# A three-layer decoder block: x fetched a step ahead and other instruction orders in the first layer, pairs of batches in the third

## Chip, cores and metric

The kernel runs on one core of a Trainium2 chip. Its time is the device time of one execution in microseconds (us), the median over several runs. Engines are named as in the profile: PE is TensorE's matmul, PEld its weight load, DVE is VectorE, ACT is ScalarE, POOL is GpSimd, SP is SyncE, which here issues all DMAs.

## The reference

The input x has 16 batches of 256 rows of 512. Three layers follow one another, each with a residual and a layer norm without scale:

```
h = silu(conv4(x)); q, k = l2norm(h @ Wq), l2norm(h @ Wk); v = h @ Wv; beta = sigmoid(h @ Wb); g = h @ Wg   # 4 heads
per head, in chunks: U = solve(I + tril(beta k k^T, -1), beta v - beta k S); o = q S + tril(q k^T) U; S += k^T U
x = layernorm(x + (rmsnorm(o) * norm_w * silu(g)) @ Wo)             # first layer ("delta")
x = layernorm(x + cross_attention(x, ctx_512))                       # second layer ("cross"), 16 heads
x = layernorm(x + q16(q8(relu(x @ w1.T + b1)) @ q8(w2).T + q16(b2))) # third layer ("ffn"), 2048 wide
```

`q8` and `q16` round to an 8-bit and a 16-bit float format.

## The kernel before

`delta_layer`, `cross_layer` and `ffn_layer` run one after another; x1 and x2 lie in device memory between them. All matmuls that need full precision split both operands into a high part and the rest, and `three_pass` (L92 to L94) adds hi x hi, hi x lo and lo x hi. So most tiles come as pairs: ScalarE copies the high part (`h_hi`, `at_hi`, `xt_hi`), then VectorE or GpSimd subtracts (`h_lo`, `at_lo`, `xt_lo`).

Every engine runs a program of its own, in order. `Signal` counts what is done, `after(eng, signal, b, k)` lets an engine wait until the k-th event of batch b is there, `back=n` means n batches earlier. A layer is a loop over batches; a step's order is written out by hand, one `step` function per engine.

**First layer.** One chunk is 128 rows, two to a batch (index c). A step of batch b also does the front half of batch nb = b + 1 (keys, Gram matrices, inverse of the 16x16 diagonal blocks), the front of mb_ = b + 2 (convolution, silu, key projection) and the back of pb = b - 1 (output projection, residual, layer norm); `ahead` and `behind` say which of these batches exist. The threads that matter here:

- Convolution: SP loads `xt` (`load_xt`); ScalarE multiplies the first tap (`convolve_first`, L617), VectorE adds three more (`convolve`, L798), ScalarE does `silu_of` and `silu_high` (L627, writes `h_hi`), GpSimd `h_low` (L1016, writes `h_lo`). TensorE's `project_k` reads both.
- Keys: ScalarE `squares`, VectorE `norms_of`, GpSimd `norm_scales`, VectorE `normalize` (L813, writes `kq`), TensorE `transpose_kq` and `gram` (L384), ScalarE `copy_gram`, VectorE `causal_part`.
- Inverse: SP sends the diagonal blocks of the Gram matrices to memory and back so that a block lies in a row (`blocks_apart`); VectorE inverts them in 15 steps (`substitute`, L840 and L843); SP sends `inv` out (L300) and reads it back as `xc` (L302, `blocks_back`); ScalarE `spread_16` (L676, L677), VectorE `turn_16` (L849, writes `y16`), TensorE `merge_xe` (L397). Then `merge_xex`, `quads_z`, `quads_y`, `half_z`, `half_y` double the inverse's size to 128, with copies by ScalarE (`copy_merge`), VectorE (`blocks_32`, `below_32`) and GpSimd (`widen_16`, `place_32`) between them.
- Output: `u_first`, `state`, `key_state`, `u_second`, `output_first` (L498), `output_second` on TensorE, with `copy_state`, `rest_of_v` on VectorE and `copy_u`, `out_square` on ScalarE between; `out_norm` and `gate` on VectorE, `out_scales` on GpSimd. A step later `transpose_att`, `att_high`, `att_low` (L893), `project_out`, then `residual`, `row_scales`, `normed`, and SP's `store`.

In SP's step, `load_xt(plus(b, 2), par)` comes first, then `blocks_apart`, `load_xn` (L283, which waits for the whole `residual` of b - 1), `blocks_back`, `store`. In ScalarE's step, `spread_16(nb)` comes last, so the next step's `squares` and `convolve_first` stand behind it. In VectorE's step, `normalize(nb, 1)` stands behind the first `convolve`.

**Third layer.** A step is one batch of 256 rows. TensorE: `up` makes 16 tiles of 128 hidden units by 256 rows, two to a PSUM bank, with 12 matmuls each; `transpose_x` (L1880) turns the next batch's x; `down` (L1910) makes two results of 128 rows by 512. ScalarE and VectorE take every other tile out of PSUM as 8-bit floats (`hidden`), ScalarE and VectorE split x (`x_high` L1936, `x_low` L1980), VectorE does `residual` and `normed`, GpSimd the scale.

Of the kernel before, what the change touches and what calls it, by code (L numbers as in the profile page):

```python
# [4 lines left out]
F32 = mybir.dt.float32  # L5
# [49 lines left out]
def batch_pairs(eng, step):  # L55


    with eng.Fori(0, B // 2 - 1) as it:
        step((it, 0), 0, 2)
        step((it, 1), 1, 2)  # L60
    step((B // 2 - 1, 0), 0, 1)
    step((B // 2 - 1, 1), 1, 0)


def steps(eng, step):


    step((0, 0), 0, 2, False)
    step((0, 1), 1, 2, True)
    with eng.Fori(1, B // 2 - 1) as it:  # L70
        step((it, 0), 0, 2, True)
        step((it, 1), 1, 2, True)
    step((B // 2 - 1, 0), 0, 1, True)
    step((B // 2 - 1, 1), 1, 0, True)
# [22 lines left out]
def delta_layer(nc, io):  # L97

    ctx = ExitStack()
    with ctx:  # L100
# [138 lines left out]

        def nth(b, n=1):  # L240
# [18 lines left out]
        def _(sp):  # L259
# [72 lines left out]
            steps(sp, step)  # L332
# [5 lines left out]
        def _(pe):  # L338
# [211 lines left out]
            def step(b, par, ahead, behind):  # L550
# [48 lines left out]
            steps(pe, step)  # L599
# [8 lines left out]
        def _(act):  # L608
# [126 lines left out]
            spread_16(b0)  # L735

            def step(b, par, ahead, behind):
# [3 lines left out]
                if ahead > 1:  # L741
                    convolve_first(mb_, par)
                copy_v(b, par, 0)
# [1370 lines left out]
```

## Time and profile before

| what | us |
|---|---|
| median of 3 runs | 1973.94 (1966.79 to 1975.92) |
| the profiled execution, its own time | 1970.26 |
| its span, first to last instruction | 1967.6 |
| PE busy | 1763.2 (90%) |
| DVE busy | 1118.2 (57%) |
| ACT busy | 666.0 (34%) |
| POOL busy | 400.1 (20%) |

The mean granted clock of TensorE is 0.954 of full speed. Matmuls overlap and their ends are modelled, so a busy PE is not PE at its peak. The first layer ends about 801 us after the start, the third begins at 1452.

### The profile page before, as it was taken

Reading aid. Unit: us, or ns where it says so; the run is one execution under the profiler, and the core shown is the slowest. Engines: PE = TensorE matmul, PEld = TensorE weight load, DVE = VectorE, ACT = ScalarE, POOL = GpSimd, SP = SyncE. Lnnn points to the kernel's source line nnn. Section 1 sums busy time; section 2 is a strip of 40 time slices with the busy share of each in tenths; the row PEclk is TensorE's granted clock in tenths of the full one; section 3 lists DMA queues with packets and bytes.
Section 4 is the critical chain, followed back from the end, with each engine's and each line's share of the span. In section 5 each row is a group of like instructions: output and inputs, shape, how many; then the busy total and the mean of one; then the engine's idle time right before and its main releaser. Section 6 shows DMA issues by size and latency. Waiting matters only on the chain. (4 is left out here: it accounts for less than half of the span.)

```text
span 1967.6 us, 39960 instructions
## 1 busy us (share of the span) xinstructions
PE 1763.2 (90%) x13928; PEld 1455.0 (74%) x13928; DVE 1118.2 (57%) x2281; ACT 666.0 (34%) x1417; POOL 400.1 (20%) x618
## 2 busy tenths in 40 slices
PE   2798888898888899589999999999959999999998
PEld 2587677777776777567777777777648889898896
DVE  4565566666666654447777777777643333323333
ACT  4343344343344442234354354354332111111111
POOL 1222233333233331212122122122100000000000
PEclk7798999999999998789999999999879999999999
DMA  4001111111111110453454454454251101101010
GB/s 148 8 18 39 39 38 38 47 53 47 40 38 38 38 28 27 134 137 101 117 149 103 119 143 107 123 135 112 62 172 66 43 21 43 42 22 43 21 43 22
DMA packets 164434, 135.96 MB, mean 69 GB/s; under 512 B 64576, under 2 KB 134400, under 8 KB 164352
## 3 DMA queue, kind: packets, MB, share of 16 engines
q1 hardware_dynamic: 164352, 135.02, 25.0%
q14 instruction: 49, 0.40, 0.1%
q8 instruction: 33, 0.54, 0.1%
HBM read 56.78 MB, written 27.33 MB: 43 GB/s over the span
## 5 line engine op out<-in xcount | busy, mean ns | idle before, releaser
L92 PE MATMUL f_bank<-f_xt_hi,f_w 128*128 128x256 f32 x1024 | 292.3, 285 | 1.8 <-DVE f_xt_lo L1980 1.8
L94 PE MATMUL f_bank<-f_xt_hi,f_w 128*128 128x256 f32 x1024 | 290.3, 284 | 0.0
L93 PE MATMUL f_bank<-f_xt_lo,f_w 128*128 128x256 f32 x1024 | 288.6, 282 | 0.0
L1990 DVE TENSOR_SCALAR f_hq<-f_bank,f_b 128x256 fp8e4<-128x256 f32 x128 | 61.8, 483 | 253.0 <-ACT f_hq L1946 252.0
L92 PEld LDWEIGHTS f_bank<-f_xt_hi,f_w 128*128 128x128 f32 x1024 | 193.9, 189 | 3.9 <-issue 2.1
L1946 ACT ACTIVATE f_hq<-f_bank,f_b 128x256 fp8e4<-128x256 f32 x128 | 60.5, 473 | 402.7 <-PE f_bank L94 402.7
L93 PEld LDWEIGHTS f_bank<-f_xt_lo,f_w 128*128 128x128 f32 x1024 | 194.6, 190 | 0.4
L94 PEld LDWEIGHTS f_bank<-f_xt_hi,f_w 128*128 128x128 f32 x1024 | 192.6, 188 | 0.0
L1622 DVE TENSOR_REDUCE c_mx<-c_bank 128x2 f32<-128x512 f32 x256 | 165.2, 686 | 35.9 <-PE c_bank L1372 35.9
L1537 ACT ACTIVATE c_pt<-c_bank 128x512 f32<-128x512 f32 x256 | 132.2, 614 | 90.3 <-PE c_bank L1389 90.3
L1637 DVE RECIPROCAL c_rec<-c_bank 128x256 f32<-128x256 f32 x64 | 112.5, 1758 | 54.1 <-PE c_bank L1405 52.5
L1910 PE MATMUL f_bank<-f_w,f_hq 128*128 128x512 fp8e4 x512 | 113.1, 379 | 1.4 <-DVE f_w L2031 1.4
L2051 POOL TENSOR_SCALAR f_va<-f_mv 128x1 f32<-128x1 f32 x32 | 7.9, 247 | 484.7 <-DVE f_mv L2006 484.7
L798 DVE SCALAR_TENSOR_TENSOR d_acc<-d_xt,d_taps,d_acc 128x256 f32<-128x256 f32 x192 | 85.6, 507 | 32.8 <-ACT d_acc L617 32.8
L1372 PE MATMUL c_bank<-c_kst,c_qst 96*128 96x256 f32 x512 | 97.5, 307 | 6.7 <-DVE c_mx L1622 4.2
L1910 PEld LDWEIGHTS f_bank<-f_w,f_hq 128*128 128x128 fp8e4 x512 | 49.9, 98 | 58.5 <-issue 1.6
L1389 PEld LDWEIGHTS c_bank<-c_qst,c_kst 98*128 98x128 f32 x512 | 69.4, 193 | 31.4 <-ACT c_pt L1537 24.6
L1389 PE MATMUL c_bank<-c_qst,c_kst 98*128 98x256 f32 x512 | 88.8, 305 | 4.3 <-DMA c_qst<-c_m_lo 3.9
L1372 PEld LDWEIGHTS c_bank<-c_kst,c_qst 96*128 96x128 f32 x512 | 76.1, 199 | 21.1 <-DVE c_mx L1622 18.7
L92 PE MATMUL d_bank<-d_w_o,d_at_hi 128*128 128x512 f32 x128 | 62.6, 489 | 29.6 <-DVE d_at_lo L893 29.6
L843 DVE TENSOR_TENSOR d_inv<-d_inv,d_prod 64x15 f32<-64x15 f32 (+7 forms) x240 | 75.2, 313 | 8.2
L384 PE MATMUL d_bank<-d_kqt 64*128 64x256 f32 x256 | 40.5, 439 | 43.2 <-DVE d_kq L813 41.7
(222 smaller groups left out, 4292.1 us busy)
## 6 DMA issues: line engine op xcount, KB each, us to landing
c_kst<-c_k_hi SPq DMA_DIRECT2D x128, 128.0 KB, 2.4
c_qst<-c_q_hi SPq DMA_DIRECT2D x128, 128.0 KB, 3.4
d_xt<-in_xt SPq DMA_DIRECT2D x16, 518.0 KB, 4.6
d_xn<-in_x SPq DMA_DIRECT2D x16, 512.0 KB, 3.4
x_scratch<-d_x SPq DMA_DIRECT2D x16, 512.0 KB, 3.2
c_xr<-x_scratch SPq DMA_DIRECT2D x16, 512.0 KB, 5.4
c_kst<-c_k_lo SPq DMA_DIRECT2D x64, 128.0 KB, 2.4
c_qst<-c_q_lo SPq DMA_DIRECT2D x64, 128.0 KB, 3.3
```

What stands on the lines that cost most here:

```text
L92: pe.matmul(out, lhi, rhi, start=first, stop=False)
L93: pe.matmul(out, lhi, rlo, start=False, stop=False)
L94: return pe.matmul(out, llo, rhi, start=False, stop=last)
L798: dve.scalar_tensor_tensor(acc[:, k, :], xt[par][:, k, t:t + L], taps[:, k, t:t + 1], acc[:, k, :], ALU.mult, ALU.add).then_inc(conv.sem, 1)
L843: dve.tensor_tensor(inv[:, i + 1:SB, 0:i + 1], inv[:, i + 1:SB, 0:i + 1], prod[:, i + 1:SB, 0:i + 1], ALU.add)\
L1372: last = pe.matmul(bank[2 + h % 2][:, c * L:(c + 1) * L], qst[par][0:STACK, h, c * P:(c + 1) * P], kst[par][0:STACK, h, :], start=True, st ...
L1389: last = pe.matmul(bank[h % GH][:, c * L:(c + 1) * L], kst[par][0:FULL, h, c * P:(c + 1) * P], qst[par][0:FULL, h, :], start=True, stop=True)
L1537: act.activation(pt[:, h % SLOTS, :], bank[h % GH][:, :], ACT.Exp, scale=SCALE).then_inc(exps.sem, 1)
L1622: dve.tensor_reduce(mx[:, :, h:h + 1].rearrange("p c o -> p (c o)"), bank[2 + h % 2][:, :].rearrange("p (c n) -> p c n", c=NC), AX.X, ALU. ...
L1637: dve.reciprocal(rec[:, :], bk_[:, L:2 * L]).then_inc(recs.sem, 1)
L1910: last = pe.matmul(bank[4 + c][:, :], hq[:, par, m, c * P:(c + 1) * P], w2[:, m, :], start=m == 0, stop=m == MT - 1)
L1990: dve.tensor_scalar(hq[:, par, m, :], bank[j % 4][:, L:2 * L], b1[:, m:m + 1], 0.0, ALU.add, ALU.max, saturate=False)\
```

## The change

First layer. SP fetches `xt` three batches ahead instead of two, after `blocks_apart` instead of first; a step function of its own (`delta_steps`) unrolls the last four steps for that. PE: `transpose_att` moves from behind `half_z` to behind `quads_z` and `quads_y`, the four pieces of `project_out` move up by one place, `project_k(mb_, par, 0, 0)` moves ahead of `u_second`. ACT: `spread_16` moves from a step's end to the next step, behind `squares` and `convolve_first`; `att_high` and `silu_high` move up, `silu_of` down. DVE: `norms_of(nb, 1)` and `normalize(nb, 1)` move up, `att_low` moves up, `residual`, `normed` and `out_norm` change places. POOL: `h_low` moves ahead of `row_scales`.

Third layer. A step is two batches: `up` makes 16 tiles of 128 by 512, one to a bank, `transpose_x` and the split of x run twice a step, `down` makes four results over two banks. `hq` and `y` are no longer doubled.

```diff
+        def delta_steps(eng, step):
+            step((0, 0), 0, 3, False)
+            step((0, 1), 1, 3, True)
+            with eng.Fori(1, B // 2 - 2) as it:
+                step((it, 0), 0, 3, True)
+                step((it, 1), 1, 3, True)
+            for n in range(B - 4, B):
+                step((n // 2, n % 2), n % 2, min(3, B - 1 - n), True)
...
@@ SP
-                if ahead > 1 and behind:
-                    load_xt(plus(b, 2), par)
                 if ahead:
                     blocks_apart(plus(b, 1), 1 - par)
+                if ahead > 2:
+                    load_xt(plus(b, 3), 1 - par)
                 if behind and ahead:
                     load_xn(plus(b, 1), 1 - par)
@@ PE
                 quads_z(b, par)
+                if behind:
+                    transpose_att(pb, 0, keys)
                 project_v(b, par, 1, 1, first, (sgs, b, 1))
                 quads_y(b)
+                if behind:
+                    transpose_att(pb, 1)
                 project_v(b, par, 1, 1, rest)
                 half_z(b, par)
                 if behind:
-                    transpose_att(pb, 0, keys)
-                    transpose_att(pb, 1)
+                    project_out(pb, 0, 0, keys)
                 half_y(b)
                 if behind:
-                    project_out(pb, 0, 0, keys)
+                    project_out(pb, 0, 1)
                 u_first(b, par)
                 if behind:
-                    project_out(pb, 0, 1)
+                    project_out(pb, 1, 0, keys)
                 state(b, par)
                 if behind:
-                    project_out(pb, 1, 0, keys)
+                    project_out(pb, 1, 1)
                 key_state(b, par)
-                if behind:
-                    project_out(pb, 1, 1)
+                if ahead > 1:
+                    project_k(mb_, par, 0, 0, (at_los, b, 1, 1) if behind else (kqts, nb))
                 u_second(b, par)
                 output_first(b, par)
                 if ahead > 1:
-                    project_k(mb_, par, 0, 0, (at_los, b, 1, 1) if behind else (kqts, nb))
                     project_k(mb_, par, 0, 1, (sgs, b))
@@ ACT
-            spread_16(b0)
...
                 if ahead > 1:
                     convolve_first(mb_, par)
+                spread_16(b)
                 copy_v(b, par, 0)
...
+                if behind:
+                    att_high(pb, 0)
                 copy_v(b, par, 1)
-                if ahead > 1:
-                    silu_of(mb_)
...
+                if behind:
+                    att_high(pb, 1)
+                if ahead > 1:
+                    silu_of(mb_)
                 gate_silu(b, par, 1)
                 copy_merge(b, HALF_Z, z3[:, :, :], part(5, slice(0, HALF), HALF), -1.0)
-                if behind:
-                    att_high(pb, 0)
-                copy_merge(b, HALF_Y, y_full[0:HALF, :, HALF:P], part(6, slice(0, HALF), HALF))
-                if behind:
-                    att_high(pb, 1)
-                copy_u(b, 1, u[:, 0, :], bank[4][:, :])
                 if ahead > 1:
                     silu_high(mb_, par)
+                copy_merge(b, HALF_Y, y_full[0:HALF, :, HALF:P], part(6, slice(0, HALF), HALF))
+                copy_u(b, 1, u[:, 0, :], bank[4][:, :])
...
                 out_square(b, 1)
-                if ahead:
-                    spread_16(nb)
@@ DVE
                     normalize(nb, np_, 0)
+                    norms_of(nb, 1)
                 if behind:
                     gate(pb, np_, 1)
-                if ahead:
-                    norms_of(nb, 1)
                 turn_16(b)
+                if ahead:
+                    normalize(nb, np_, 1)
                 if ahead > 1:
                     convolve(mb_, par, 1)
-                if ahead:
-                    normalize(nb, np_, 1)
-                if ahead > 1:
                     convolve(mb_, par, 2)
...
-                below_32(b)
-                if ahead:
-                    substitute(nb, 0, 5)
                 if behind:
                     att_low(pb, 0)
-                if ahead:
-                    substitute(nb, 5, 7)
+                below_32(b)
                 if behind:
                     att_low(pb, 1)
                 if ahead:
-                    substitute(nb, 7, 10)
+                    substitute(nb, 0, 8)
                 copy_state(b)
                 if behind:
                     residual(pb, np_, 0)
                 rest_of_v(b, par)
                 if ahead:
-                    substitute(nb, 10, SB - 1)
+                    substitute(nb, 8, SB - 1)
+                out_norm(b, 0)
                 if behind:
                     residual(pb, np_, 1)
+                if ahead > 1:
+                    norms_of(mb_, 0)
+                gate(b, par, 0)
+                if behind:
                     normed(pb, np_, 0)
-                out_norm(b, 0)
+                out_norm(b, 1)
                 if behind:
                     normed(pb, np_, 1)
-                gate(b, par, 0)
-                if ahead > 1:
-                    norms_of(mb_, 0)
-                out_norm(b, 1)
@@ POOL
-                if behind:
-                    row_scales(plus(b, -1), 0)
                 if ahead > 1:
                     h_low(mb_, par)
                 if behind:
+                    row_scales(plus(b, -1), 0)
+                out_scales(b, 0)
+                if behind:
                     row_scales(plus(b, -1), 1)
-                out_scales(b, 0)
@@ ffn_layer
+    N = 2 * L
...
-        hq = sb("hq", [P, 2, MT, L], F8)
+        hq = sb("hq", [P, MT, N], F8)
...
+                for m in range(MT):
+                    pe.wait_ge(w_los, m * PIECES // MT + 1)
+                    after(pe, hq_v if m % 2 else hq_s, b, (m - 4) % MT // 2 + 1, 0 if m >= 4 else 1)
+                    for k in range(KT):
+                        last = three_pass(pe, bank[m % 4][:, :],
+                                          (w1[0][:, k, m * P:(m + 1) * P], w1[1][:, k, m * P:(m + 1) * P]),
+                                          (xt_hi[:, k, :], xt_lo[:, k, :]), k == 0, k == KT - 1)
...
             def step(b, par, ahead):
                 up(b)
                 if ahead:
-                    transpose_x(plus(b, 1), 1 - par)
+                    transpose_x(plus(b, 1), 1 - par, 0)
                 pe.wait_ge(w2_q, PIECES)
-                down(b, par)
+                down(b, 0)
+                if ahead:
+                    transpose_x(plus(b, 1), 1 - par, 1)
+                for n in range(1, OUTS):
+                    down(b, n)
```

## Rows read from the trace of the kernel before

**Rows 1.** Busy by stretch: time, us, PE, PEld, DVE, ACT, POOL, granted clock, DMA.

```profile
400.00:500.00 100.00, 86.05 (x696) 70.42 (x695) 65.69 (x171) 42.76 (x98) 32.56 (x52) 0.98 0.15 38
...
1500.00:1600.00 100.00, 100.00 (x761) 88.92 (x760) 34.67 (x67) 15.31 (x33) 5.63 (x14) 1.00 0.12 42
```

**Rows 2.** Waits of PE from 100 to 780 us: total, times, longest.

```profile
PE d_bank L384 <- DVE d_kq L813: 39.6, 13, 4.5
PE d_bank L92 <- DVE d_at_lo L893: 29.6, 14, 3.4
```

**Rows 3.** Timeline of PE, first layer: start, duration, what, idle time before it.

```profile
71.44 1.23 PE L384 MATMUL d_bank<-d_kqt 64*128 64x256 f32 x8 [2.13 <-DVE d_kq L813]
...
640.47 1.13 PE L384 MATMUL d_bank<-d_kqt 64*128 64x256 f32 x8 [2.97 <-DVE d_kq L813]
...
657.54 0.49 PE L92 MATMUL d_bank<-d_w_o,d_at_hi 128*128 128x512 f32 x1 [1.95 <-DVE d_at_lo L893]
...
668.37 0.39 PE L92 MATMUL d_bank<-d_w_kb,d_h_hi 128*128 128x260 f32 x1 [0.58 <-POOL d_h_lo L1016]
...
685.10 1.13 PE L384 MATMUL d_bank<-d_kqt 64*128 64x256 f32 x8 [2.21 <-DVE d_kq L813]
```

**Rows 4.** Timeline of ACT, silu_high, first and last of 14 in steps 0 to 13.

```profile
90.45 1.05 ACT L627 ACTIVATE d_h_hi<-d_acc 128x1024 fp32r<-128x1024 f32 x1
...
705.25 1.05 ACT L627 ACTIVATE d_h_hi<-d_acc 128x1024 fp32r<-128x1024 f32 x1
```

**Rows 5.** Timeline of ACT at one step's start.

```profile
441.60 0.40 ACT L676 ACTIVATE d_x<-d_xc,d_consts 128x128 f32<-128x128 f32 x1 [3.65 <-DMA d_xc<-inv_scratch]
...
446.23 1.70 ACT L617 ACTIVATE d_acc<-d_xt,d_taps 128x256 f32<-128x256 f32 x4 [3.33 <-DMA d_xt<-in_xt]
```

**Rows 6.** Timeline of DVE around the same step's start.

```profile
430.13 2.31 DVE L843 TENSOR_TENSOR d_inv<-d_inv,d_prod 64x48 f32<-64x48 f32 x1
...
447.97 2.14 DVE L798 SCALAR_TENSOR_TENSOR d_acc<-d_xt,d_taps,d_acc 128x256 f32<-128x256 f32 x4 [2.80 <-ACT d_acc L617]
450.03 0.74 DVE L813 TENSOR_TENSOR d_kq<-d_bank,d_rn 128x256 f32<-128x256 f32 x2
```

**Rows 7.** Timeline of POOL, h_low.

```profile
430.03 2.34 POOL L1016 TENSOR_TENSOR d_h_lo<-d_acc,d_h_hi 128x1024 fp32r<-128x1024 f32 x1
```

**Rows 8.** Timeline of SP's queue: start and duration of the issue.

```profile
435.57 0.41 SPq L283 DMA_DIRECT2D d_xn<-in_x  x1
436.23 0.47 SPq L300 DMA_DIRECT2D inv_scratch<-d_inv  x1
439.25 0.39 SPq L302 DMA_DIRECT2D d_xc<-inv_scratch  x1
```

**Rows 9.** Timeline of PE: output_first and the next step's merge_xe.

```profile
430.79 1.06 PE L498 MATMUL d_bank<-d_u,d_pt 128*128 128x128 f32 x8
...
446.13 0.64 PE L397 MATMUL d_bank<-d_e,d_y 128*32 128x128 f32 x16
```

**Rows 10.** Chain that ended last, third layer: transposes and down projection.

```profile
1521.80 0.87 PE f_bank L1880 x8
1522.67 6.91 PE f_bank L1910 x32
...
1922.37 0.87 PE f_bank L1880 x8
```

**Rows 11.** Timeline of PE, second layer: 512-column matmuls, first and last of 17.

```profile
1016.56 0.39 PE L93 MATMUL c_bank<-c_w_o,c_o_hi 128*128 128x512 f32 x1
...
1020.28 0.40 PE L94 MATMUL c_bank<-c_w_o,c_o_lo 128*128 128x512 f32 x1
```

**Rows 12.** Chain that ended last, start of the third layer.

```profile
1460.66 1.07 ACT f_w L1952
...
1462.89 1.29 DVE f_xt_lo L1980 x2
...
1464.42 0.55 PE f_bank L92
```

More of the change, by code:

```diff
@@ L330, in step @@
                     store(plus(b, -1), 1 - par)
-            steps(sp, step)
+            delta_steps(sp, step)
             store((B // 2 - 1, 1), 1)
@@ L597, in step @@
                     project_k(mb_, par, 1, 1, (y_s, b, 4, 1))
-            steps(pe, step)
+            delta_steps(pe, step)
             last_b = (B // 2 - 1, 1)
@@ L778, in step @@
                 out_square(b, 1)
-                if ahead:
-                    spread_16(nb)
-            steps(act, step)
+            delta_steps(act, step)
             for c in range(NC):
@@ L958, in step @@
                 if ahead > 1:
+                    convolve(mb_, par, 1)
                     convolve(mb_, par, 2)
@@ L1101, in step @@
                 out_scales(b, 1)
-            steps(pool, step)
+            delta_steps(pool, step)
             for c in range(NC):
@@ L1861, in step @@
                     load(plus(b, 2), par)
-                after(sp, o_s, b)
-                sp.dma_start(io["out"][index(b)].rearrange("(c p) d -> p c d", p=P), y[par][:, :, :]).then_inc(out_sent[par], 16)
-            batch_pairs(sp, step)
-            for par in range(2):
-                sp.wait_ge(out_sent[par], 16 * (B // 2 + 1))
+                for i in range(2):
+                    after(sp, o_s, b, NC * (i + 1))
+                    sp.dma_start(io["out"][index(b) * 2 + i].rearrange("(c p) d -> p c d", p=P), y[:, i, :, :]).then_inc(out_sent[i], 16)
+            batch_pairs(sp, step, B // 2)
+            for i in range(2):
+                sp.wait_ge(out_sent[i], 16 * (B // 2 + 1))
         @block.tensor
@@ L1899, in down @@
-            def down(b, par):
-                after(pe, hq_s, b, MT // 2 - 1)
-                after(pe, hq_v, b, MT // 2 - 1)
-                for c in range(NC):
-                    after(pe, fqs, b, c + 1, 1)
-                    stand_alone(pe)
-                    for m in range(MT):
-                        if c == 0 and m == MT - 2:
-                            after(pe, hq_s, b)
-                            after(pe, hq_v, b)
-                            stand_alone(pe)
-                        last = pe.matmul(bank[4 + c][:, :], hq[:, par, m, c * P:(c + 1) * P], w2[:, m, :],
-                                         start=m == 0, stop=m == MT - 1)
-                    last.then_inc(down_mm.sem, 1)
+                for m in range(MT):
[5 more added lines that the diff above has]
+                                          (xt_hi[:, k, :], xt_lo[:, k, :]), k == 0, k == KT - 1)
+                    last.then_inc(up_mm.sem, 1)
@@ new lines, in down @@
+            def down(b, n):
+                if n == 0:
+                    after(pe, hq_s, b, MT // 2 - 1)
+                    after(pe, hq_v, b, MT // 2 - 1)
+                if n >= 2:
+                    after(pe, fqs, b, n - 1)
+                else:
+                    after(pe, fqs, b, OUTS - 1 + n, 1)
+                stand_alone(pe)
+                for m in range(MT):
+                    if n == 0 and m == MT - 2:
+                        after(pe, hq_s, b)
+                        after(pe, hq_v, b)
+                        stand_alone(pe)
+                    last = pe.matmul(bank[4 + n % 2][:, :], hq[:, m, n * P:(n + 1) * P], w2[:, m, :],
+                                     start=m == 0, stop=m == MT - 1)
+                last.then_inc(down_mm.sem, 1)
@@ L1959, in step @@
             def step(b, par, ahead, behind):
-                for j in range(MT // 2):
-                    hidden(b, par, j)
-                    if not behind and j >= PIECES // 2:
-                        i = 2 * j - PIECES
+                for m in range(0, MT, 2):
+                    hidden(b, m)
+                    if not behind and m >= PIECES:
+                        i = m - PIECES
                         act.wait_ge(w2_in[i], 16)
@@ L1966, in step @@
                 if ahead:
-                    x_high(plus(b, 1))
-            steps(act, step)
+                    for i in range(2):
+                        x_high(plus(b, 1), i)
+            steps(act, step, B // 2)
         @block.vector
@@ L2025, in step @@
             def step(b, par, ahead, behind):
-                for j in range(MT // 2):
-                    hidden(b, par, j)
-                    if not behind and j >= PIECES // 2:
-                        i = 2 * j - PIECES + 1
+                for m in range(1, MT, 2):
+                    hidden(b, m)
+                    if not behind and m >= PIECES:
+                        i = m - PIECES
                         dve.wait_ge(w2_in[i], 16)
@@ L2032, in step @@
                 if ahead:
-                    x_low(plus(b, 1))
+                    x_low(plus(b, 1), 0)
                 residual(b, par, 0)
-                residual(b, par, 1)
-                normed(b, par, 0)
-                normed(b, par, 1)
-            steps(dve, step)
+                if ahead:
+                    x_low(plus(b, 1), 1)
+                for n in range(1, OUTS):
+                    residual(b, par, n)
+                    normed(b, n - 1)
+                normed(b, OUTS - 1)
+            steps(dve, step, B // 2)
         @block.gpsimd
```

186 lines of the change are left out of this document (92 added, 94 removed).

## The prediction

> **What bounds the kernel now.** I read the busy time by stretch first, because the program is three layers one after another, each with its own limit. In the third layer [rows 1], the second row, TensorE is busy all of the time at the full 2.4 GHz, with VectorE at a third: only the number and length of matmuls count there. In the first layer [rows 1], the first row, TensorE shows 86% and VectorE 66%, so something makes TensorE wait. The second layer is not edited; I leave it at its time.
>
> Next I read who makes TensorE wait in the first layer [rows 2]: the Gram matmuls (L384) wait 39.6 us for the normalized keys `d_kq`, the output projection (L92 from `d_at_hi`) 29.6 us for `d_at_lo`. Where they fall is in the timeline [rows 3]. From the Gram wait at 640.47 to the next at 685.10 is one step of 44.63 us, at full clock, and in it lie 1.95 us for `d_at_lo`, 0.58 us for `d_h_lo` and 2.21 us for `d_kq`: 4.74 us of waiting, so 39.9 us of TensorE work. That is the floor of a step if nothing is left out, and nothing is. The whole layer runs slower than this step: `silu_high` starts at 90.45 and, 13 steps later, at 705.25 [rows 4], 47.3 us a step. The other 2.7 us are longer `d_kq` waits and the clock: those 100 us stand at a mean granted clock of 0.98, so a part of them ran at the 1.2 GHz level. So a step can give back at most 47.3 - 39.9 = 7.4 us.
>
> **First layer, wait by wait.** *The keys.* `d_kq` at 450.03 comes behind a convolution that started at 447.97, after VectorE sat 2.80 us waiting for ScalarE's first tap [rows 6]; that tap started at 446.23 after 3.33 us for the DMA of `d_xt`, and ahead of it the `spread_16` of 441.60 had held ScalarE 3.65 us for the DMA of `d_xc` [rows 5]. The change cuts all three: x is fetched a step ahead, `squares` and the first tap no longer stand behind `spread_16`, and `normalize(nb, 1)` stands ahead of the convolutions. The squares then follow TensorE's `project_k` directly, some 2.3 us earlier, and VectorE needs 0.74 us for `d_kq` once GpSimd has the scale. I estimate `d_kq` about 1 us before the Gram matmuls. This wait goes; the convolutions that come later have until `silu_of`, more than 6 us on.
>
> *The attention.* `transpose_att` moves from behind `half_z` to behind `quads_z` and `quads_y`, `att_low` moves ahead of the substitution. Between the first transpose and `project_out` now stand two halves of `project_v`, `quads_y` and `half_z`, an estimated 4.6 us of TensorE work, against one ScalarE and one VectorE pass over 128x512, about 0.6 to 0.7 us each. The 1.95 us go.
>
> *`d_h_lo`.* `silu_high` moves ahead of `copy_u`, which waited for `u_first`, and `h_low` moves ahead of `row_scales`, which waited for the residual. GpSimd then starts it several us earlier, and the 0.58 us go, though its reader `project_k(mb_, 0, 0)` is itself moved ahead of `u_second`. What it costs: while `h_lo` ran for 2.34 us [rows 7] a VectorE sum over 48 elements that began 0.10 us later lasted 2.31 us [rows 6], near all of it. The Trainium skill states why, in "SBUF — State Buffer", section "SBUF: two separate sides": the port pair that VectorE and GpSimd share is an exclusive lock, and a VectorE instruction with two SBUF inputs blocks against a GpSimd one that reads SBUF. The trace agrees, 2.31 against 2.34 us. After the change this block falls into `substitute(nb, 0, 8)`, which must end before `copy_state`. I cost it at nothing, because VectorE waits there for TensorE's `state` anyway; if that cover is gone it is 2 us a step.
>
> *What is late next.* The tightest new chain is that of the inverse. SP issues `load_xn` ahead of the store of `inv`, and `load_xn` waits for `residual(pb, 1)`, which is now behind `out_norm(b, 0)`, thus behind `output_first(b)`. From the issue of `d_xn` at 435.57 over `d_inv` at 436.23 and `d_xc` at 439.25 [rows 8] to `spread_16` at 441.60 [rows 5] is 6.0 us. Ahead of it come a square, a reduction and a residual (0.6 + 0.7 + 1.7 us), behind it the spread and the 32x32 transpose (0.7 + 0.45), and about 1 us of semaphores: an estimated 10.5 us from the end of `output_first` to `y16`. TensorE needs `y16` in `merge_xe`. Today that is 431.85 to 446.13 = 14.3 us later [rows 9]; one `project_k` (1.5 us) moves out of the interval and the 0.58 us go, which leaves 12.2 us. So the chain fits with 1 to 2 us to spare. The other new wait, `u_second` for `rest_of_v`, is covered by the `project_k` now ahead of it. VectorE, in order, is busy 0.657 x 47.3 = 31 us a step and has 40 us. The xt load now follows the block loads in SP's queue, and half a step lies between it and its reader.
>
> The sum per step: 39.9 us, plus 0.4 us for one more change between kinds of matmul and for small waits (bounds: 0 from the floor, 2.2 if one wait as long as a `d_kq` wait of rows 3 stays). 47.3 - 40.3 = 7.0 us, times 13 steps: **91 us**. The first step and the last two I take at nothing: the first has a `d_kq` wait of 2.13 us [rows 3] to lose, the second to last another, while in the last the inverse comes relatively later; bounds +3 and -5.
>
> **Third layer.** Each three-pass product has 512 moving columns instead of 256, so 192 matmuls serve two batches instead of one. Before: the transposes start at 1521.80 and, 13 batches later, at 1922.37, a period of 30.81 us; 0.87 and 6.91 us are transposes and down projection [rows 10], so the 192 matmuls take 23.0 us, 0.120 us each. The length of a 512-column matmul of the same type with its own weight load is in the second layer at full clock: 16 intervals from 1016.56 to 1020.28 [rows 11] give 0.2325 us. Two of 0.120 against one of 0.2325: 0.0075 x 192 = 1.44 us a pair, 11.5 us over 8 pairs. Bounds: nothing if it is 0.240, and 37 us if it is as short as the down projection's 6.91 / 32 = 0.216; I take the row of the same type. The evictions double to 128x512, about 0.6 to 0.7 us [rows 12], against 2.8 us of TensorE for a tile; four banks cover them. Down projection and transposes keep their columns. With two banks for four results, VectorE must empty one within 3.5 us, and its residual takes about 2.5.
>
> Against it stands the start: two x tiles must land, and the second is transposed only when the first has been split. The first took from 1460.66 to 1464.42 [rows 12], 3.8 us; one more such round I take at the same 3.8 us (bounds 0 and 6). Net **-7.7 us**.
>
> The TensorE page of the Trainium skill ("TensorE: Matmul & The Clock Gate", section "Wait — 56ns, not 53.3ns?") gives a warm matmul N / 2.4 GHz plus a fixed 2.5 ns. By it a pair saves only the fixed cost, 2.5 ns x 192 x 8 = 3.8 us, an estimate that the start would eat. The trace does not agree with the rule here: 0.120 us stands 13 ns over 256 columns at 2.4 GHz and 0.2325 us stands 19 ns over 512.
>
> **Sum.** 91 + 8 = 99 us off the profiled execution's 1970.3 us (span 1967.6 and 2.7 around it; 0.2% under the 1973.9 median): **1872 us**.
>
> **Rivals.** *A: part of the waits comes back.* The inverse, or VectorE's in-order chain behind the `h_lo` block, comes 2 us late each step. For it: the margin is 1 to 2 us, built of estimates. Against: VectorE's 9 us of slack. 13 x 2 = 26 us less gain: 1898.
> *B: the long matmul is as short as the down projection's.* At 0.216 us the layer gains 37 instead of 11.5 us: 1846. For it: both have 512 columns at the same clock; against: rows 11.
> *C: the third layer gains nothing.* If the price per column stays as it is, 0.240, only the start is left, +3.8: 1883. The fixed-cost rule makes nearly this of it, 1880.
> *D, slower than before.* The store of `inv` stuck in SP behind `load_xn`: with the block's 512 KB ahead of it, its landing decides. It begins to cost when `y16` is more than about 1.5 us late and turns the change to a loss when the round over memory takes 6.0 + 1.5 + 7.6 = 15 us instead of 6.0. At 17 us it would give 1997. Rows 8 show nothing near it.
>
> **How the numbers follow.** Forecast 0.57, A 0.22, B 0.10, C 0.08, D 0.03. Forecast and C lie together. Range 1842 to 1906: below, B with the step at its floor; above, A with C; what is left out is D, more than 2.5 us lost a step, and B's extreme. The three runs shown spread over 9 us; about 0.5% (10 us) is what a measurement of this kernel can tell from no change. A, B, C and the forecast are all faster by more than that: 0.95; within it and slower share D and what I have not seen, 0.03 and 0.02.
>
> **What would show it.** Right: `silu_high` spaced by 40 to 41 us; no wait of L384 for `d_kq` nor of L92 for `d_at_lo`; ScalarE's first tap without a wait for `d_xt`; mean clock near 1.0 in the first layer; third layer's period near 60.2 us a pair, 512-column matmuls 0.23 us apart. Wrong: a new wait of L397 for `d_y` (A, D), of L490 for `d_v`, or L92 for `d_h_lo`; a period of 57 us (B) or 61.6 us (C).

## The result and the profile after

The changed kernel takes 1866.4 us (median of 4 runs, 1866.0 to 1871.9) against 1970.4 us of the kernel before in the same runs (1966.2 to 1975.9): a ratio of 0.9477, 95% interval 0.9443 to 0.9511. The forecast was 1872 us in a range of 1842 to 1906. The span of the profiled execution went from 1967.6 to 1864.2 us, 103.4 us less. By layers: the second layer's first transpose of x starts at 728.45 instead of 824.32 us, so the first layer gives 95.9 us; from the third layer's first DMA issue to the end it is 507.7 instead of 515.6 us, 7.9 us less; the second layer, not edited, is 0.4 us longer.

Busy time by stretch after (the columns of [rows 1]):

```profile
400.00:500.00 100.00, 99.20 (x824) 83.00 (x822) 74.60 (x198) 46.92 (x103) 33.87 (x52) 1.00 0.17 44
...
1500.00:1600.00 100.00, 100.00 (x443) 76.01 (x442) 25.36 (x40) 12.48 (x19) 3.33 (x8) 1.00 0.13 42
```

TensorE went from 86% to 99% in the first layer, and the granted clock from 0.98 to 1.00. In the third the matmul count (443 for 761) shows the longer matmuls; it was and is full. The steps of the first layer, from ScalarE's first tap in step 0 to that of step 13:

```profile
63.05 1.71 ACT L629 ACTIVATE d_acc<-d_xt,d_taps 128x256 f32<-128x256 f32 x4
...
584.58 1.70 ACT L629 ACTIVATE d_acc<-d_xt,d_taps 128x256 f32<-128x256 f32 x4
```

521.53 / 13 = 40.12 us a step. By `silu_high`, the row of [rows 4], it is 40.19, where [rows 4] gave 47.3 and the forecast was 40.3:

```profile
83.19 1.04 ACT L639 ACTIVATE d_h_hi<-d_acc 128x1024 fp32r<-128x1024 f32 x1
...
605.62 1.05 ACT L639 ACTIVATE d_h_hi<-d_acc 128x1024 fp32r<-128x1024 f32 x1
```

No tap waits for x any more, as it did in [rows 5]. Who makes TensorE wait from 100 to 720 us (total, times, longest):

```profile
PE d_bank L416 <- ACT d_d L693: 5.5, 7, 1.5
PE d_bank L528 <- DVE d_att L898: 5.4, 2, 2.8
PE d_bank L407 <- DVE d_y L859: 3.8, 2, 3.5
PE d_bank L381 <- DVE d_kq L823: 1.7, 4, 0.5
PE d_bank L500 <- DVE d_v L885: 1.6, 2, 0.8
PE d_bank L394 <- issue: 0.9, 3, 0.3
...
PE d_bank L394 <- DVE d_pt L833: 0.3, 1, 0.3
```

Both large waits of [rows 2] have gone: L92 stands in no row of the list, and the Gram (L394, L384 before) waits 1.2 us in the list, none of it for `d_kq`. All nine rows of the list make 20.1 us; the two of [rows 2] alone made 69.2. Two of the rows are of the kind that the prediction named as signs of being wrong: L407 for `d_y`, and L500 (L490 before) for `d_v`. Both stand in the last two steps alone. The 3.5 us of L407 is in the last step, which e8 comes back to; the waits of L528 come behind the last step, at 700 to 704 us.

The waits are not all of the gain. Over the 12 steps between the first taps of steps 1 and 13, TensorE before was idle 69.1 of 570.4 us and busy 501.3, at a mean granted clock of 0.96; after, it is idle 7.7 of 480.3 us and busy 472.6, at 1.00. So of 90 us, 61 are waits; the other 29 are busy time, for nearly the same matmuls (3958 and 3938 in the records).

How tight the Gram now is shows at one step's start; the rows are of ACT, DVE and PE:

```profile
377.76 1.06 PE L508 MATMUL d_bank<-d_u,d_pt 128*128 128x128 f32 x8
...
387.97 0.68 DVE L815 TENSOR_REDUCE d_ss<-d_sq 128x8 f32<-128x512 f32 x1
...
388.69 0.40 ACT L688 ACTIVATE d_x<-d_xc,d_consts 128x128 f32<-128x128 f32 x1 [1.79 <-DMA d_xc<-inv_scratch]
...
389.98 0.44 DVE L859 STREAM_TRANSPOSE d_y<-d_x 128x256 f32<-128x256 f32 x1
...
390.96 0.76 DVE L823 TENSOR_TENSOR d_kq<-d_bank,d_rn 128x256 f32<-128x256 f32 x2 [0.55 <-POOL d_rn L1016]
...
391.39 0.65 PE L407 MATMUL d_bank<-d_e,d_y 128*32 128x128 f32 x16
...
391.97 1.13 PE L394 MATMUL d_bank<-d_kqt 64*128 64x256 f32 x8
```

The inverse's transpose (L859) ends 0.97 us ahead of `merge_xe` (L407). The keys end at 391.72, 0.25 us ahead of the Gram (L394), not 1 us, and the Gram's weight load is put down as having stood 0.20 us for them.

The lock between VectorE and GpSimd has moved as foreseen, from [rows 6] and [rows 7] into `substitute(nb, 0, 8)`; first GpSimd's row, then VectorE's:

```profile
407.81 2.38 POOL L1021 TENSOR_TENSOR d_h_lo<-d_acc,d_h_hi 128x1024 fp32r<-128x1024 f32 x1 [5.98 <-ACT d_h_hi L639]
```

```profile
407.83 2.41 DVE L850 TENSOR_TENSOR d_prod<-d_diag,d_inv 64x48 f32<-64x48 f32 x1
```

The third layer in the chain that ended last, one pair of batches to the next (as [rows 10]), and the layer's start (as [rows 12]):

```profile
1480.67 0.87 PE f_bank L1893 x8
1481.54 3.45 PE f_bank L1922 x16
1485.00 0.87 PE f_bank L1893 x8
1485.87 10.36 PE f_bank L1922 x48
...
1541.03 0.87 PE f_bank L1893 x8
```

```profile
1365.56 1.07 ACT f_w L1968
...
1372.05 0.79 PE f_bank L92
```

The period is 60.36 us a pair (forecast 60.2); less transposes and down projection (15.55) that is 44.81 us for 192 matmuls, 0.2334 us each. The start takes 6.5 us where it took 3.8.

### The profile page after: what moved, and what is told of

The parts are those of the page before. It is cut to its first block and busy times, and to the rows that moved or that the text cites. A ratio compares the mean times of both kernels' runs of the same rounds, so it can differ in the third digit from the quotient of the medians.

```text
span 1864.2 us, 35942 instructions
## 1 busy us (share of the span) xinstructions
PE 1725.2 (93%) x12392; PEld 1352.6 (73%) x12392; DVE 1108.9 (59%) x2217; ACT 651.5 (35%) x1353; POOL 405.5 (22%) x618
## 5 line engine op out<-in xcount | busy, mean ns | idle before, releaser
L2008 DVE TENSOR_SCALAR f_hq<-f_bank,f_b 128x512 fp8e4<-128x512 f32 x64 | 48.1, 751 | 279.5 <-PE f_bank L94 279.5
L92 PE MATMUL f_bank<-f_xt_hi,f_w 128*128 128x512 f32 x512 | 203.5, 397 | 1.5 <-DVE f_xt_lo L1999 1.5
L94 PE MATMUL f_bank<-f_xt_hi,f_w 128*128 128x512 f32 x512 | 203.6, 398 | 0.0
L93 PE MATMUL f_bank<-f_xt_lo,f_w 128*128 128x512 f32 x512 | 203.4, 397 | 0.0
L1962 ACT ACTIVATE f_hq<-f_bank,f_b 128x512 fp8e4<-128x512 f32 x64 | 44.0, 687 | 359.1 <-PE f_bank L94 359.1
L92 PEld LDWEIGHTS f_bank<-f_xt_hi,f_w 128*128 128x128 f32 x512 | 96.7, 189 | 26.4 <-issue 1.9
L93 PEld LDWEIGHTS f_bank<-f_xt_lo,f_w 128*128 128x128 f32 x512 | 96.7, 189 | 23.9
L94 PEld LDWEIGHTS f_bank<-f_xt_hi,f_w 128*128 128x128 f32 x512 | 96.5, 189 | 22.5
L1394 PEld LDWEIGHTS c_bank<-c_qst,c_kst 98*128 98x128 f32 x512 | 69.4, 193 | 31.4 <-ACT c_pt L1542 24.6
L92 PE MATMUL c_bank<-c_xt_hi,c_w_q 128*128 128x256 f32 x256 | 72.5, 283 | 1.5 <-DVE c_w_q L1665 1.5
L850 DVE TENSOR_TENSOR d_prod<-d_diag,d_inv 64x15 f32<-64x15 f32 (+7 forms) x240 | 69.0, 287 | 7.7
L93 PE MATMUL c_bank<-c_xt_lo,c_w_q 128*128 128x256 f32 x256 | 72.4, 283 | 0.0
```

Of the source, the lines that this page charges most:

```text
L92: pe.matmul(out, lhi, rhi, start=first, stop=False)
L93: pe.matmul(out, lhi, rlo, start=False, stop=False)
L94: return pe.matmul(out, llo, rhi, start=False, stop=last)
L850: dve.tensor_tensor(prod[:, i + 1:SB, 0:i + 1], bcast(diag[:, i + 1:SB, i:i + 1], below), bcast(inv[:, i:i + 1, 0:i + 1], below), ALU.mult ...
L1394: last = pe.matmul(bank[h % GH][:, c * L:(c + 1) * L], kst[par][0:FULL, h, c * P:(c + 1) * P], qst[par][0:FULL, h, :], start=True, stop=True)
L2008: dve.tensor_scalar(hq[:, m, :], bank[m % 4][:, :], b1[:, m:m + 1], 0.0, ALU.add, ALU.max, saturate=False)\
```

## The experiments

Every kernel but e7 is the changed kernel with the edit shown, so a loss is the part's worth inside the new order. Losses of a step are from the spacing of the first taps, steps 0 to 13.

**e1_old_third: the third layer of before under the new first layer.**

```diff
 def ffn_layer(nc, io):
-    N = 2 * L
-    xt_hi = sb("xt_hi", [P, KT, N], F32R)
+    xt_hi = sb("xt_hi", [P, KT, L], F32R)
...
```

> The changed first layer with the third layer of before (one batch a step, 256 columns). If the two layers' gains are separate, as the traces put it (95.9 us in the first, 7.9 us in the third), it takes 1874 us, and the third layer's period is 30.8 us a batch again. If the third layer's edit is worth nothing, 1866.

Measured: 1873.6 us (1871.3 to 1874.4), ratio 0.9519 (0.9455 to 0.9583). By the medians the third layer is worth 7.2 us, near its stretch in the trace (7.9). The intervals of the two ratios overlap; the trace carries it: the first layer's step is 40.12 us as after, the third layer's period 30.81 us a batch as before. So the two layers' gains add up.

**e2_x_late: x asked for where it was.**

```diff
 def step(b, par, ahead, behind):
+    if ahead > 1 and behind:
+        load_xt(plus(b, 2), par)
     if ahead:
         blocks_apart(plus(b, 1), 1 - par)
-    if ahead > 2:
-        load_xt(plus(b, 3), 1 - par)
```

> The changed kernel, but SP fetches x two batches ahead and first in its step, as before. Theory: spread_16 now stands behind the first tap, so a late x holds the tap, the spread, turn_16 and the keys behind it: the Gram matmuls wait 4 to 5 us a step again, 13 x 4.5 = 58 us more, 1925 us. Rival: the orders on ScalarE and VectorE did it all and x a step ahead is worth nothing: 1866.

Measured: 1962.4 us (1955.3 to 1969.0), ratio 0.9967 (0.9932 to 1.0003): nearly the whole gain is gone, some 60% more than I expected of it. The timeline, DVE, SP, ACT and PE:

```profile
479.61 0.54 DVE L921 TENSOR_SCALAR d_x<-d_x,d_mv,d_rs 128x512 f32<-128x512 f32 x1
...
480.64 0.38 SPq L312 DMA_DIRECT2D d_xc<-inv_scratch  x1
...
481.28 0.39 SPq L316 DMA_DIRECT2D x_scratch<-d_x  x1
481.92 0.39 SPq L289 DMA_DIRECT2D d_xt<-in_xt  x1
...
493.62 1.70 ACT L629 ACTIVATE d_acc<-d_xt,d_taps 128x256 f32<-128x256 f32 x4 [13.60 <-DMA d_xt<-in_xt]
...
496.71 1.08 PE L407 MATMUL d_bank<-d_e,d_y 128*32 128x128 f32 x16 [11.15 <-DVE d_y L859]
```

The request (L289) stands on SP behind the inverse's read-back (L312) and the store of the previous batch (L316); `normed` (L921), which the store also needs, had ended at 480.15. The request had the same place in the kernel before: x is asked for 9.0 to 10.4 us after the start of `output_first` in e2 and 9.6 to 11.3 before. What changed is ScalarE, which is ready for the tap 7.5 us after `output_first`, where it was ready at 12 to 14 while `spread_16` stood ahead. So the tap waits 6.5 to 13.6 us instead of 2.0 to 3.3.

In the new order `spread_16` stands behind the tap, so the late x holds the inverse too, and PE waits for it in `merge_xe`, 76.5 us in 12 waits, and not at the Gram as I had expected. Two things made the loss larger than expected. In five of the twelve steps x took 7.3 to 11.7 us from issue to tap, in the others 4.5 to 5.7, which is some 24 us above the usual. And TensorE's busy time over 12 steps is 28.6 us longer than after, at a granted clock of 0.93. The new fetch is thus not one gain among several: the other orders rest on it.

**e7_only_x: the other way round, the kernel before with x asked for a step ahead and nothing else.**

```diff
-    if ahead > 1 and behind:
-        load_xt(plus(b, 2), par)
     if ahead:
         blocks_apart(plus(b, 1), 1 - par)
+    if ahead > 2:
+        load_xt(plus(b, 3), 1 - par)
...
-steps(sp, step)
+delta_steps(sp, step)
```

> The kernel before with SP's order alone changed: x of the convolution asked for three batches ahead at the other place, all else as before. Theory (the gain of the first layer is made of several waits that end one after another): the tap's wait of 3.33 us for xt goes; ScalarE then reaches the wait for the inverse and the squares earlier, and of the 7.2 us a step some 1.5 to 3 go: 1966 to 1970 less 13 x 1.5 to 3 = 1927 to 1950 us; the Gram's wait for d_kq gets shorter and the one for at_lo (1.9 to 2.1 us a step) stays. Rival (the fetch alone makes the gain, because undoing it alone lost nearly all of it): 1880 us or less, taps 41 us apart. Rival 2 (nothing waits on x that does not wait on something else): same as before, 1966 to 1970 us.

Measured: 1943.4 us (1940.5 to 1945.5), ratio 0.9831 (0.9789 to 0.9872). PE's waits:

```profile
PE d_bank L92 <- DVE d_at_lo L903: 27.5, 13, 3.2
PE d_bank L394 <- DVE d_kq L823: 14.5, 13, 1.2
```

The Gram's wait falls from 39.6 to 14.5 us, that for `d_at_lo` stays at 2.1 us a step as in [rows 2]. Alone the fetch gives about a third of the gain, so "x makes it all", which e2 by itself would suggest, is wrong.

**e3_keys_late: the first convolution ahead of the second keys on VectorE again.**

```diff
 turn_16(b)
+if ahead > 1:
+    convolve(mb_, par, 1)
 if ahead:
     normalize(nb, np_, 1)
 if ahead > 1:
-    convolve(mb_, par, 1)
     convolve(mb_, par, 2)
```

> The changed kernel with normalize(nb, 1) behind the first convolution on VectorE again. Theory: the keys come 1.7 to 2.1 us later, and they were ready only 0.25 us ahead of the Gram matmuls, so TensorE waits 1.5 to 1.9 us a step: 20 to 25 us more, 1888. Rival: with x there early the order of the two makes no difference: 1866.

Measured: 1876.1 us (1874.7 to 1876.4), ratio 0.9534 (0.9470 to 0.9598), about 10 us slower by the medians where I expected 22; the intervals of the ratios overlap, and the steps show it, 40.64 us for 40.12. The wait I expected is there, and the granted clock stays at 1.00:

```profile
PE d_bank L394 <- DVE d_kq L823: 14.2, 12, 1.5
```

The loss is half for two reasons: the wait is 1.1 us a step instead of 1.5 to 1.9, and other waits go in its place. Over the 12 steps from step 1 on, the Gram (L394) waits 13.7 us for the keys and L381 2.2; in the kernel after the Gram waited 1.4 us, none for the keys, L381 1.7, and `turn` (L416) 4.6 for ScalarE, which is gone in e3. So TensorE is idle 15.8 us instead of 7.7, 8.1 more. PE's busy time is the same in both, 472.6 us over these 12 steps, 39.4 us a step at the full clock: that is the floor.

**e4_att_late: the attention's transposes, `att_high` and `att_low` at their places of before** (PE, ScalarE and VectorE; `h_low` stays early).

```diff
 quads_z(b, par)
-transpose_att(pb, 0, keys)
...
 half_z(b, par)
-project_out(pb, 0, 0, keys)
+transpose_att(pb, 0, keys)
+transpose_att(pb, 1)
 half_y(b)
-project_out(pb, 0, 1)
+project_out(pb, 0, 0, keys)
```

> The changed kernel with the attention transposes, att_high, att_low and project_out where they were before. Theory: the wait for d_at_lo of 1.95 us a step comes back and nothing else: 25 us more, 1891. Rival: this wait was only the place where an earlier lateness of VectorE showed, and with the other orders it is gone: 1866.

Measured: 1954.8 us (1947.9 to 1959.3), ratio 0.9920 (0.9893 to 0.9948): 87 us, where I expected 25. The wait is not the 1.95 us of [rows 3] but 4 us a step. The rows of POOL, DVE and PE say why:

```profile
452.10 0.18 DVE L849 TENSOR_TENSOR d_prod<-d_diag,d_inv 64x28 f32<-64x28 f32 x1
452.21 2.34 POOL L1024 TENSOR_TENSOR d_h_lo<-d_acc,d_h_hi 128x1024 fp32r<-128x1024 f32 x1 [5.20 <-ACT d_h_hi L638]
...
452.32 2.27 DVE L852 TENSOR_TENSOR d_inv<-d_inv,d_prod 64x28 f32<-64x28 f32 x1
...
455.92 0.68 DVE L902 TENSOR_TENSOR d_at_lo<-d_bank,d_at_hi 128x512 fp32r<-128x512 f32 x1
456.65 0.79 PE L92 MATMUL d_bank<-d_w_o,d_at_hi 128*128 128x512 f32 x1 [4.00 <-DVE d_at_lo L902]
```

`h_low`, early now, locks VectorE in the stretch of the substitution that stands ahead of `att_low` again: the sum over 28 elements (L852) takes 2.27 us where the product of the same size beside it takes 0.18. The 2 us that the prediction had costed at nothing have lost their cover.

**e10_att_h_late: e4, and also `silu_high`, `h_low` and `project_k(mb_, 0, 0)` as before**, to tell the lock from the place. Beside e4's edit:

```diff
-    project_k(mb_, par, 0, 0, (at_los, b, 1, 1) if behind else (kqts, nb))
 u_second(b, par)
 output_first(b, par)
+    project_k(mb_, par, 0, 0, (at_los, b, 1, 1) if behind else (kqts, nb))
...
-    silu_high(mb_, par)
 copy_u(b, 1, u[:, 0, :], bank[4][:, :])
+    silu_high(mb_, par)
...
-    h_low(mb_, par)
     row_scales(plus(b, -1), 0)
+    h_low(mb_, par)
```

> The kernel with the attention transposes late (as in e4_att_late), and also silu_high, h_low and project_k(mb, 0, 0) at their places of before; x, the keys and the third layer stay as after. Theory (in e4_att_late the lock of h_low, 2.3 us, fell into DVE's stretch ahead of att_low and made the wait for at_lo 4.0 us instead of 1.95): the wait of the output projection for at_lo falls back to about 2 us a step, the granted clock rises above e4's 0.91 to 0.95, and though more is undone the kernel is faster than e4_att_late: by 14 x 2.0 = 28 us at least, about 1927 us, and down to 1905 us if the clock comes back to 1.00. Rival (the place of the transposes alone costs 5 us a step): at_lo wait still about 4 us, 1950 us or more. h_lo's wait of before, 0.58 us a step, may return.

Measured: 1928.2 us (1922.3 to 1935.5), ratio 0.9780 (0.9742 to 0.9818). More is undone and it is 27 us faster than e4. The same wait is back at its old size, on PE:

```profile
435.24 0.51 PE L92 MATMUL d_bank<-d_w_o,d_at_hi 128*128 128x512 f32 x1 [1.98 <-DVE d_at_lo L901]
```

e10 undoes three things at once, so by itself it does not single out the lock; the rows do. From the first transpose (L528) to `att_low` it is 5.44 us in e4 and 3.42 in e10, 2.02 us apart, and the locked row in e4 is 2.09 us over its neighbour. `silu_high`, which stands ahead of `att_high` in e4, costs nothing there: `at_hi` is ready at 452.61, 3.3 us ahead of `att_low`.

**e6_h_late: `silu_high` behind `copy_u` and `h_low` behind `row_scales` again, the product that reads them left early.**

```diff
-    silu_high(mb_, par)
 copy_merge(b, HALF_Y, y_full[0:HALF, :, HALF:P], part(6, slice(0, HALF), HALF))
 copy_u(b, 1, u[:, 0, :], bank[4][:, :])
+    silu_high(mb_, par)
...
-    h_low(mb_, par)
     row_scales(plus(b, -1), 0)
+    h_low(mb_, par)
```

> The kernel after with silu_high behind the second copy_u and h_low behind the first row_scales, as before; project_k(mb, 0, 0) stays ahead of u_second. Theory: the product that was moved ahead needs h_hi and h_lo, which come about 3 to 4 us later, so PE waits for h_lo in project_k each step by 3 to 4 us and u_second stands behind it: 14 x 3 to 4 = 42 to 56, 1908 to 1922 us, more if the granted clock falls below 0.96 in the windows of the first layer as it did with a wait of 4.0 us a step. DVE's product of 2.4 us beside h_low in substitute (0.9 without it) moves to another place of DVE or goes. Rival: some other wait absorbs it, 1866 to 1880 us.

Measured: 1947.2 us (1945.4 to 1955.2), ratio 0.9863 (0.9817 to 0.9910), 25 us above the upper end I gave for a clock that holds; I had allowed more if it fell, and over the steps it is 0.95. The wait is of the size expected; what follows it is not in it. PE's row, and then two stretches of e6 (columns as in [rows 1]), the 4 us behind this wait and a stretch a little later:

```profile
418.23 0.39 PE L92 MATMUL d_bank<-d_w_kb,d_h_hi 128*128 128x260 f32 x1 [3.75 <-POOL d_h_lo L1021]
```

```profile
418.20:422.20 4.00, 3.97 (x20) 3.97 (x21) 1.95 (x11) 0.00 (x0) 0.00 (x0) 0.57 0.00 2
424.00:430.00 6.00, 6.00 (x47) 5.75 (x46) 5.67 (x11) 2.29 (x7) 4.39 (x6) 1.00 0.33 99
```

Behind an idle time of 3.75 us the granted clock is 0.57 for 4 us, nearly all of it at the 1.2 GHz level: 0.43 x 4 = 1.7 us more. Wait and clock make 5.5 us; the steps of e6 are 5.7 us longer than after. In e4 it is the same sum: 4.2 us of wait and steps 5.8 us longer. The short waits of e3 show no such second part.

**e5_spread_early: ScalarE's `spread_16` at the end of the step again, ahead of squares and tap.**

```diff
     convolve_first(mb_, par)
-spread_16(b)
 copy_v(b, par, 0)
...
 out_square(b, 1)
+if ahead:
+    spread_16(nb)
```

> The kernel after with ScalarE's spread_16 of the next batch back at the end of the step, ahead of squares(nb, 1) and the first tap. Theory (the stretch between the steps is tight: keys are ready 0.25 us before the Gram, the spread's inverse rows land about 1.8 us after ScalarE asks for them): squares(nb, 1) starts 1.5 to 2 us later, the second normalized keys with it, so the Gram waits 1.3 to 1.8 us a step: 14 x 1.3 to 1.8 = 18 to 25 us, 1884 to 1891 us, and the rows show waits for d_kq of about 1.5 us a step in transpose_kq or gram. Rival (rows_of inverse land no later than ScalarE comes to them, or DVE is the later one anyway): no difference, 1866 us. Second rival, from the two runs where a late operand cost far more than its own wait (a wait of 4 us or more each step also brought stretches at the lower clock): 1920 us or more.

Measured: 1906.5 us (1906.1 to 1909.5), ratio 0.9651 (0.9611 to 0.9691): 34 us of loss by the ratios (40 by the medians) for 18 to 25 expected. The keys are late as expected, but the longer wait is another (PE's waits):

```profile
PE d_bank L407 <- DVE d_y L861: 24.0, 14, 3.5
PE d_bank L394 <- DVE d_kq L825: 6.4, 13, 0.8
```

While ScalarE sits on the inverse's DMA, the squares are late, and on VectorE the inverse's own transpose (`turn_16`) stands behind the reduction of these squares (L817 at 408.68, L861 at 410.69). What was looked for at the Gram is met a stage earlier, at `merge_xe`.

**e8_inverse_first: on SP the inverse's way over memory ahead of the load of x for the residual.**

```diff
-    if behind and ahead:
-        load_xn(plus(b, 1), 1 - par)
     if ahead:
         blocks_back(plus(b, 1))
+    if behind and ahead:
+        load_xn(plus(b, 1), 1 - par)
```

> The kernel after with the inverse's return (blocks_back) issued ahead of load_xn on SP. Theory (the spread's wait of 1.8 us for the inverse is off the path, since squares(nb, 1) and the tap run ahead of it and DVE's turn_16 is ready a microsecond before merge_xe): no difference, 1864 to 1868 us, the spread's wait shorter by the 0.6 us of one issue. Rival (the inverse is the tightest of the chains and ends the step): up to 0.6 us a step, 1858 to 1860 us. Rival on the other side: load_xn comes later and residual waits for it, 1870 us or more.

Measured: 1861.9 us (1861.3 to 1864.2), ratio 0.9423 (0.9384 to 0.9462); by the medians 4.5 us faster, though the intervals of the two ratios overlap. The trace shows where: the first tap of step 13 stands at 584.41 us against 584.58, so the regular steps gain nothing. From there to the second layer it is 138.9 instead of 143.9 us. SP's queue and PE in the last step, first of the kernel after:

```profile
661.05 0.40 SPq L293 DMA_DIRECT2D d_xn<-in_x  x1
661.56 0.46 SPq L310 DMA_DIRECT2D inv_scratch<-d_inv  x1
...
668.55 0.65 PE L407 MATMUL d_bank<-d_e,d_y 128*32 128x128 f32 x16 [3.54 <-DVE d_y L859]
```

and of e8:

```profile
657.62 0.46 SPq L310 DMA_DIRECT2D inv_scratch<-d_inv  x1
659.54 0.38 SPq L312 DMA_DIRECT2D d_xc<-inv_scratch  x1
...
665.01 0.64 PE L407 MATMUL d_bank<-d_e,d_y 128*32 128x128 f32 x16 [1.22 <-DVE d_y L859]
```

The inverse does stand behind `load_xn`, as rival D had it, but it costs only where the step has less work to hide it. Of the 5 us, 2.6 are L407's wait; TensorE is also busy 1.4 us less there, at a granted clock of 0.93 for 0.91.

**e9_bf16: the third layer's halves of w1 and x kept as bf16 instead of fp32r.**

```diff
-w1 = [sb(f"w1{i}", [P, KT, FF], F32R) for i in range(2)]
+w1 = [sb(f"w1{i}", [P, KT, FF], BF16) for i in range(2)]
...
-xt_hi = sb("xt_hi", [P, KT, N], F32R)
-xt_lo = sb("xt_lo", [P, KT, N], F32R)
+xt_hi = sb("xt_hi", [P, KT, N], BF16)
+xt_lo = sb("xt_lo", [P, KT, N], BF16)
...
```

> The kernel after; in the third layer the high and low halves of w1 and of x are kept as bf16 instead of fp32r (the same three products per tile, each half with fewer bits, so the sum is less exact). This measures rival B's price by itself: is the 0.2325 us of a 512-column product that of the type? Theory (the spacing is that of the shape and of the granted clock, and fp32r costs no more than another type): no difference, 1866 us, 192 products in 44.8 us a pair, 0.233 us each. Rival (fp32r costs the 0.017 us above 512 columns at the full clock, 0.216 us by the arithmetic of rival B): 8 x 192 x 0.017 = 26 us less, 1840 us, pair period 57.1 us. Small effects beside it: weights and x halves are half the bytes for ACT and DVE to write, at the layer's start alone.

Measured: 1840.1 us (1838.0 to 1843.9), ratio 0.9318 (0.9289 to 0.9347). PE, first and last of 28 matmuls, after (fp32r operands, which these rows print as f32) and then e9:

```profile
1497.70 0.40 PE L93 MATMUL f_bank<-f_xt_lo,f_w 128*128 128x512 f32 x1
...
1504.00 0.40 PE L93 MATMUL f_bank<-f_xt_lo,f_w 128*128 128x512 f32 x1
```

```profile
1498.10 0.38 PE L93 MATMUL f_bank<-f_xt_hi,f_w 128*128 128x512 bf16 x1
...
1503.93 0.38 PE L93 MATMUL f_bank<-f_xt_hi,f_w 128*128 128x512 bf16 x1
```

6.30 / 27 = 0.2333 us against 5.83 / 27 = 0.2159 us at the same full clock; the period of a pair is 57.0 us. So rival B's price exists, and belongs to the type: 26 us less, as it said.

**e11_both: e9 with e8's order on SP.** Its edits are the two diffs of e8 and e9 together.

> The kernel of e9_bf16 with SP's order of e8_inverse_first (the inverse's return ahead of load_xn); the third layer's halves in bf16 here too, so less exact. If both act by themselves, the time is that of e9_bf16 less 4 to 5 us: 1862 us if the type costs nothing, 1836 us if rival B's price is the type's.

Measured: 1833.6 us (1832.9 to 1834.3), ratio 0.9287 (0.9259 to 0.9315). It was run beside e9 and is 6.5 us faster with no overlap, which settles that e8's order is worth something. It is the fastest version here, but its third layer keeps fewer bits; with the types left alone the fastest is e8.

## Why the prediction was right, point by point

The gain came out at 103.4 us in the profiled execution, 4.7 above the sum of 91 and 7.7, well inside the range. The mechanism held: the named waits went, the steps run at the full clock, the third layer pays less per product. Several terms were off in size, in part against each other, so that the sum lies so near is partly luck.

- **Floor of a step.** Half a microsecond lower than read: 39.4 us of TensorE work, where one step of before less its three named waits gave 39.9. That step does show 39.88 us busy at the full clock, so no wait was overlooked in it; what makes the same matmuls half a microsecond shorter is open.
- **0.4 us of small waits.** 0.64 us (7.7 us over 12 steps), a little over the 0.4. With the lower floor the step came out at 40.2 instead of 40.3 us, by `silu_high` on both sides: 92.4 us over 13 steps instead of 91.
- **Keys.** The wait goes, as said; the margin was mis-sized, 0.25 us for 1 us. The squares were early, but their reduction (L815, 387.97) stands on VectorE behind the first normalization, and from its end to the keys, over GpSimd's scale, it is 2.3 us more. I had counted the squares' gain and not the queue behind them. e3 shows that any further delay is paid.
- **Attention.** The 1.95 us go under the cover that was named. e4 and e10 show what the cover hides: 2 us of wait in the old order and 4 us with the lock ahead of `att_low`.
- **`d_h_lo` and the lock.** The wait goes, the lock is hidden in `substitute(nb, 0, 8)`; e4 shows it uncovered. The exclusive lock that the Trainium skill states in "SBUF — State Buffer", section "SBUF: two separate sides", agrees with the rows after too: 2.41 us of VectorE beside 2.38 of GpSimd.
- **The inverse.** The terms listed for the chain add up to 11.15 us, not to 10.5, so the margin was 1 us and not 1 to 2. It is 0.97 us at the step shown: 11.6 us from the end of `output_first` (L508) to the end of `turn_16` (L859), in an interval of 12.6 us where 12.2 were read. In the last step it is negative by 3.5 us, as the bound of -5 allowed.
- **First and last steps at nothing.** They gave 3.5 us (95.9 less 92.4), just above the bound of +3. The start gave it: the first tap of step 0 stands at 63.05 us instead of 67.22, and e5, which puts `spread_16` back ahead of it, has it at 66.85. From the first tap of step 13 to the second layer it is 143.9 us for 143.5; e8's order would give some 5 there.
- **Third layer.** The 512-column price was taken from the row of the same type in another layer, 0.2325 us, and is 0.2334. So the products gave 10.1 us over 8 pairs by the period, 11.0 from the first product to the end, where 11.5 were forecast. The start costs 2.7 us and its DMA 0.4, for 3.8. Net -7.9 for -7.7, as both terms came out smaller.
- **Rivals.** A: no wait of 2 us a step came back. B: refuted for fp32r by the period, and shown for bf16. C: refuted, 0.2334 and not 0.240. D: its mechanism is there in the last step alone.

What the prediction did not have is the price of failure: its rival A counted 2 us a step and no word of the clock. Against the kernel after, over the same 12 steps, TensorE was idle longer by 8.1 us in e3, 23.3 in e5, 30.5 in e10, 47.2 in e4 and 48.5 in e6. Its busy time grew by nothing in e3, and by 8.7, 13.4, 27.0 and 24.6 us in the others, at granted clocks of 1.00, 0.99, 0.98, 0.94 and 0.95. So beyond e3's short waits a wait that came back cost some 40 to 60% more than its length. The losses of e2 to e6 sum to about 300 us, three times the gain, since any one late operand in the new order brings a good part of it back, e3's keys the least (10 us).

## What to carry to other kernels

Take the floor of a step as TensorE's busy time over several steps that run at the full clock (before, at 0.96, it would have read 41.8 us for 39.4), and price a schedule by it once every named wait has work in front of it; then list, for each new cover, what stands in the same engine's queue ahead of the producer. Undoing one part of a schedule measures how the new order leans on it, doing it alone measures what it brings; the two differed by a factor of three here. A price per instruction is taken from a row of the same type and size, even if it lies in another layer.

## What was not expected of the hardware

- bf16 and fp32r differ in a 128x512 matmul with its own weight load at 2.4 GHz: 0.2159 against 0.2333 us. The rule of the Trainium skill ("TensorE: Matmul & The Clock Gate", section "Wait — 56ns, not 53.3ns?"), 512 columns / 2.4 GHz + 2.5 ns = 0.2158 us, agrees with the bf16 rows to 0.1 ns and not with fp32r, which takes 17.5 ns more. Whether the moving data or the weights cost that (their load shows 0.19 against 0.10 us) wasn't tried.
- An idle time of 3.75 to 4 us on TensorE was followed by matmuls at the 1.2 GHz level, 0.57 (e6) and 0.61 (e4) granted over the next 4 us; waits up to 1.5 us in e3 left it at 1.00.
- In e2 the x asked for at 481.92 us was counted as landed at 493.5, 11.6 us later, though the DMA engines moved nothing after 488. In seven of twelve steps it took 4.5 to 5.7 us from issue to tap, in the other five 7.3 to 11.7. What held it is open.
